# Slot tables computed inside the mixing stage, and the second expert matrices fetched once per slot

## What was changed

The routing stage is gone. Its DVE instructions are now `place_slots`, which DVE runs at the end of its part of the mixing stage, as soon as the last `ends` are set; SyncE writes the filler rows from the mixing stage as well, while POOL may still be scattering rows. Some of its temporaries now lie in the tile `at`. The resident `w2p` (8 MB for the core) and its eight loads are gone. Instead `load(i)` of the experts' stage, after the rows and `b1` of a slot, also fetches the 1 MB of W2 of that slot's expert into one of two buffers of `w2s`; from slot 2 on this waits until `down(i - 2)` is done. `down(i)` waits for its buffer. TensorE's wait for `b2_set` moves from ahead of the slots to the first `down`, ScalarE runs one small Gelu ahead of its first real work, and DVE computes `mody` after the first slot's input instead of before it.

```diff
+        NS2 = SLOTS + 2
+        amount = sb("amount", [P, E])
+        over = at[:, 1].rearrange("p t d -> p (t d)")[:, 0:E * NT].rearrange("p (e n) -> p e n", e=E)
...
+        past, come, inside, row = (at[:, 0].rearrange("p t d -> p (t d)")[:, i * NS2 * E:(i + 1) * NS2 * E]
+                                   .rearrange("p (n e) -> p n e", e=E) for i in range(4))
...
-        W2_IN_MIX = 6
...
-                def load_weights(e):
-
-                    sp.dma_start(g.w2p[:, e, :, :, :].rearrange("p s k n -> p s (k n)"), g.w2_rows[e]
-                                 ).then_inc(g.w2_in, 16)
-
...
-                    for e in range(n * W2_IN_MIX // NCH, (n + 1) * W2_IN_MIX // NCH):
-                        load_weights(e)
-
-                sp.wait_ge(scattered, 16 * NT)
-                for e in range(W2_IN_MIX, E):
-                    load_weights(e)
+
+                sp.wait_ge(tails_set, 1)
+                for e in range(E):
+                    r = sp.value_load(tails[0:1, e:e + 1], min_val=e * REGION, max_val=e * REGION + NTOK)
+                    sp.dma_start(g.sorted_h[bass.ds(r, TS), :].rearrange("(n p) d -> p n d", p=P),
+                                 g.filler[:].unsqueeze(1).to_broadcast([P, NB, ROW])).then_inc(tails_out, 16)
                 for i in range(NX):
                     sp.wait_ge(x1_out[i], 16 * len(range(i, NCH, NX)))
+                sp.wait_ge(tails_out, 16 * E)
...
+                def place_slots():
+
+                    def link(ins):
+                        link.n += 1
+                        ins.then_inc(dve, 1)
+                        v.wait_ge(dve, link.n)
+                    link.n = 0
+                    nc.vector.tensor_copy(tails[:], g.ends[:]).then_inc(tails_set, 1)
+
+                    link(nc.vector.tensor_tensor(amount[:], g.ends[:], region, ALU.subtract))
+                    link(nc.vector.tensor_tensor(over, amount[:].unsqueeze(2).to_broadcast([P, E, NT]),
+                                                 g.const[:, C_THR:C_THR + NT].unsqueeze(1).to_broadcast([P, E, NT]),
+                                                 ALU.is_gt))
...
+                    nc.vector.tensor_scalar(g.expert[:], exp_f[:], float(E - 1), None, ALU.min)
...
+                    nc.vector.tensor_scalar(g.start[:], some[:], float(FILL), None, ALU.add)
...
+                v.wait_ge(placed, NCH * PLACED)
+                place_slots()
...
-def stage_route(nc, g):
-    with ExitStack() as ctx:
-        sb, pb, sem = open_stage(nc, ctx)
-        NS2 = SLOTS + 2
-        amount = sb("amount", [P, E])
...
-        with nc.Block() as block:
-            @block.sync
-            def _(sp):
-                sp.wait_ge(tails_set, 1)
-                for e in range(E):
-                    r = sp.value_load(tails[0:1, e:e + 1], min_val=e * REGION, max_val=e * REGION + NTOK)
-                    sp.dma_start(g.sorted_h[bass.ds(r, TS), :].rearrange("(n p) d -> p n d", p=P),
-                                 g.filler[:].unsqueeze(1).to_broadcast([P, NB, ROW])).then_inc(tails_out, 16)
-                sp.wait_ge(tails_out, 16 * E)
-
-            @block.vector
-            def _(v):
-                def link(ins):
-                    link.n += 1
-                    ins.then_inc(dve, 1)
-                    v.wait_ge(dve, link.n)
-                link.n = 0
-                nc.vector.tensor_copy(tails[:], g.ends[:]).then_inc(tails_set, 1)
...
         mody = sb("mody", [P, B, D])
         ht = sb("ht", [P, 2, NB, ROW])
         b1c = sb("b1c", [P, 2, FC])
+        warm = sb("warm", [P, 1])
         number = sb("number", [P, 2, NB])
         index = sb("index", [P, 2, NB], i32)
         batch = sb("batch", [P, B, NB])
...
         ge = sb("ge", [P, FC, TS])
         gp2 = sb("gp2", [P, 2, 2, FC, TS], fp16)
         ys = sb("ys", [P, 2, NB, D])
+        w2s = sb("w2s", [P, 2, 2, FC, D], fp16)
         ps_x = pb("ps_x", [P, KC, TS])
         ps_1 = pb("ps_1", [P, NB1, Q, TS])
         ps_y = pb("ps_y", [P, NB, CH])
...
             sem("x_turned"), sem("x_hi"), sem("x_lo"), sem("f_done"), sem("g_done"), sem("g_hi"), sem("g_lo"),
             sem("y_done"), sem("y_copied"))
         y_out = [sem(f"y_out{i}") for i in range(2)]
+        w2_in = [sem(f"w2_in{i}") for i in range(2)]
         xg_in = [sem(f"xg_in{i}") for i in range(2)]
         steps, holds = sem("steps5"), sem("holds")
         numbered, prepared, y_ready, xg_set = sem("numbered5"), sem("prepared"), sem("y_ready5"), sem("xg_set")
...
                     e = sp.value_load(g.expert[0:1, i:i + 1], min_val=0, max_val=E - 1)
                     sp.dma_start(b1c[:, u, :], g.b1_cols[bass.ds(e, 1)].rearrange("a p n -> p (a n)")
                                  ).then_inc(h_in[u], 16)
+                    if i >= 2:
+                        sp.wait_ge(y_done, NB * (i - 1))
+                    sp.dma_start(w2s[:, u, :, :, :], g.w2_rows[bass.ds(e, 1)].rearrange("a p s (k n) -> p (a s) k n", n=D)
+                                 ).then_inc(w2_in[u], 16)
 
                 load(0)
                 sp.wait_ge(zeroed, 1)
...
                     load(i)
                 for u in range(2):
                     sp.wait_ge(h_in[u], 32 * len(range(u, SLOTS, 2)))
+                    sp.wait_ge(w2_in[u], 16 * len(range(u, SLOTS, 2)))
 
             @block.gpsimd
             def _(gp):
...
                 def down(i):
 
                     e = pe.value_load(g.expert[0:1, i:i + 1], min_val=0, max_val=E - 1)
+                    pe.wait_ge(w2_in[i % 2], 16 * (i // 2 + 1))
+                    if i == 0:
+                        pe.wait_ge(b2_set, 1)
                     for n in range(NB):
                         if i:
                             pe.wait_ge(y_copied, (i - 1) * NB + n + 1)
...
                                 pe.wait_ge(g_lo, i * NQ + f // Q + 1)
                             for h, w in ((0, 0), (0, 1), (1, 0)):
                                 mm = nc.tensor.matmul(ps_y[:, n, 0:D], gp2[:, i % 2, h, f, n * P:(n + 1) * P],
-                                                      g.w2p[:, bass.ds(e, 1), w, f, :].rearrange("p a n -> p (a n)"),
+                                                      w2s[:, i % 2, w, f, :],
                                                       start=False, stop=(f == FC - 1 and h == 1))
                         mm.then_inc(y_done, 1)
 
                 turn_in(0)
                 pe.wait_ge(ones_set, 2)
-                pe.wait_ge(b2_set, 1)
-                pe.wait_ge(g.w2_in, 16 * E)
                 for i in range(SLOTS):
                     up(i)
                     if i + 1 < SLOTS:
...
                     act.wait_ge(x_turned, i + 1)
                     nc.scalar.activation(hp[:, i % 2, 0, :, :], ps_x[:], ACT.Copy, scale=scale_of(S_H)).then_inc(x_hi, 1)
 
+                nc.scalar.activation(warm[:], g.filler[:, 0:1], ACT.Gelu)
                 high_in(0)
                 for i in range(SLOTS):
                     for q in range(NQ):
...
                         nc.vector.tensor_tensor(ys[:, u, n, :], ys[:, u, n, :], xg[:, u, n, :], ALU.add
                                                 ).then_inc(y_ready, 1)
 
+                turned_in(0)
                 nc.vector.tensor_scalar(mody[:], g.mod[:, :, 3, :], scale_of(S_OUT), None, ALU.mult).then_inc(mody_set, 1)
-                turned_in(0)
                 v.wait_ge(b2_in, 16)
                 nc.vector.tensor_scalar(b2s[0:3], b2s[0:3], g.ffn[0:3, S_B2:S_B2 + 1], None, ALU.mult).then_inc(b2_set, 1)
                 v.wait_ge(mody_set, 1)
...
         g.start = sb("start", [P, SLOTS + 2], i32)
         g.numbered = sem("numbered")
         g.parts_out = [sem(f"parts_out{i}") for i in range(NPARTS)]
-        g.mix_in, g.w2_in = sem("mix_in"), sem("w2_in")
+        g.mix_in = sem("mix_in")
         g.ones_in = [sem(f"ones_in{i}") for i in range(2)]
         g.loaded = [sem(f"loaded{i}") for i in range(2)]
         g.ffn = sb("ffn", [P, 7])
...
             g.parts = buffer("parts", [P, NPARTS, 2, CH], fp16)
             if 1 in stages: stage_qkv(nc, g)
             if 2 in stages: stage_attention(nc, g)
-        g.w2p = sb("w2p", [P, E, 2, FC, D], fp16)
         with ExitStack() as mid:
             g.h2 = mid.enter_context(nc.sbuf_tensor("h2", [P, NT, ROW], fp32))
             if 3 in stages: stage_mix(nc, g)
-            if 4 in stages: stage_route(nc, g)
         if 5 in stages: stage_experts(nc, g)
```

More of the change, by code:

```diff
@@ L1297, in stage_mix @@
         x1_v = g.x1_rows.rearrange("(n t p) d -> n p t d", p=P, t=TPC)
+        NS2 = SLOTS + 2
+        amount = sb("amount", [P, E])
+        over = at[:, 1].rearrange("p t d -> p (t d)")[:, 0:E * NT].rearrange("p (e n) -> p e n", e=E)
+        tiles = sb("tiles", [P, E])
+        cum = sb("cum", [P, 2, E])
+        first = sb("first", [P, E])
+        shift = sb("shift4", [P, E])
+        past, come, inside, row = (at[:, 0].rearrange("p t d -> p (t d)")[:, i * NS2 * E:(i + 1) * NS2 * E]
```

(33 more changed lines are left out.)

## The computation

```python
sa, ca, ga, sb, cb, gb = modulation(c)
h = layernorm(x) * (1 + ca) + sa
x = x + ga * (softmax(causal(q @ k.T * scale + alibi)) @ v @ W_o.T)      # q, k, v from h @ W_qkv.T
h = layernorm(x) * (1 + cb) + sb
expert_idx = argmax(einsum('bsd,de->bse', h, Wg) + bg)
y = gelu(h @ W1[e] + b1[e]) @ W2[e] + b2[e]                              # for e = expert_idx of the token
x = x + gb * y
```

## The kernel as it stood

| | us |
|---|---|
| median of 3 runs | 1309.88 (1306.58 to 1313.77) |
| the profiled execution's own time | 1310.71 |
| its span in the profile | 1308.6 |
| busy: PE, DVE, ACT, POOL | 1154.8, 964.0, 886.7, 543.6 |
| mean granted TensorE clock | 0.937 of full speed |
| transfers over the span | 120.54 MB, 92 GB/s |

### One profiled run, no edit

The page is one execution under the profiler, slowest core; times in us unless marked ns, Lnnn a source line. Parts: engine busy times, 40 slices in busy tenths (PEclk is TensorE's granted clock), DMA queues, the critical chain, the costliest instruction groups (busy, mean ns, idle before and its releaser), DMA issues. The chain is left out here.

```text
span 1308.6 us, 26932 instructions
## 1 busy us (share of the span) xinstructions
PE 1154.8 (88%) x9544; PEld 583.9 (45%) x9544; DVE 964.0 (74%) x1588; ACT 886.7 (68%) x1773; POOL 543.6 (42%) x887
## 2 busy tenths in 40 slices
PE   7969588899999999999999999996991499999995
PEld 4535222332333333333333332321870399999994
DVE  5645698898899999999989999930692266666663
ACT  4655146688788888888888888885660366666662
POOL 3000034455555746656666410200384134444443
PEclk9989588899899999999999999998995699999998
DMA  9996601151141241342421400001994212212210
GB/s 315 308 238 185 139 5 37 38 103 58 55 93 53 70 91 38 86 80 70 87 75 38 75 6 6 10 10 38 279 331 175 65 57 65 72 57 65 64 50 1
DMA packets 97763, 120.54 MB, mean 92 GB/s; under 512 B 30869, under 2 KB 81305, under 8 KB 96414
## 3 DMA queue, kind: packets, MB, share of 16 engines
q1 hardware_dynamic: 91682, 106.20, 30.4%
q0 software_dynamic: 5952, 12.62, 2.9%
HBM read 84.19 MB, written 37.99 MB: 93 GB/s over the span
## 5 line engine op out<-in xcount | busy, mean ns | idle before, releaser
L1154 DVE TENSOR_REDUCE part<-ps_s 128x2 f32<-128x1024 f32 (+2 forms) x576 | 636.5, 1158 | 62.6 <-PE ps_s L1019 41.8
L1116 ACT ACTIVATE pr<-ps_w 128x512 f32<-128x512 f32 (+2 forms) x1152 | 579.0, 578 | 136.6 <-PE ps_w L1044 129.7
L1044 PE MATMUL ps_w<-qh,kh 53*128 53x512 f16 (+3 forms) x1280 | 333.1, 357 | 21.3 <-DMA qh<-mrow 12.6
L1064 PE MATMUL ps_o<-pr,vall 128*32 128x512 f32 (+3 forms) x2560 | 306.4, 552 | 0.3
L1019 PE MATMUL ps_s<-kh,qh 51*128 51x512 f16 (+3 forms) x1280 | 268.9, 363 | 30.6 <-DVE part L1154 21.9
L1044 PEld LDWEIGHTS ps_w<-qh,kh 53*128 53x128 f16 x1280 | 96.8, 95 | 276.7 <-ACT pr L1116 222.9
L1199 POOL TENSOR_SCALAR_AFFINE_SELECT pr<-pr 128x512 f32<-128x512 f32 x128 | 80.3, 638 | 198.7 <-ACT pr L1116 197.9
L1237 POOL TENSOR_SCALAR wst<-wst,ffn 128x256 f32<-128x256 f32 x128 | 118.4, 925 | 100.3 <-ACT pr L1116 98.8
L1846 ACT ACTIVATE ge<-ps,b1c,ffn 128x256 f32<-128x256 f32 x184 | 92.6, 553 | 88.3 <-PE ps L1795 88.3
L1868 DVE SCALAR_TENSOR_TENSOR gp<-ge,ffn,gp 128x512 f16<-128x512 f32 x92 | 70.5, 766 | 98.1 <-ACT gp L1849 98.1
L1795 PE MATMUL ps<-hp,w1p 128*128 128x256 f16 x1104 | 127.9, 277 | 7.1 <-DVE hp L1861 3.7
(11 more groups left out here) (212 smaller groups left out, 1116.0 us busy)
## 6 DMA issues: line engine op xcount, KB each, us to landing
w1p<-in_w_dram SPq DMA_DIRECT2D x8, 1024.0 KB, 7.9
w1p<-in_w SPq DMA_DIRECT2D x8, 1024.0 KB, 10.1
qk_rows<-parts SPq DMA_DIRECT2D x64, 128.0 KB, 2.9
wst<-in_w_dram SPq DMA_DIRECT2D x16, 512.0 KB, 4.4
wst<-in_w SPq DMA_DIRECT2D x16, 512.0 KB, 3.4
w_rows<-parts SPq DMA_DIRECT2D x16, 512.0 KB, 3.3
w2p<-w_rows SPq DMA_DIRECT2D x8, 1024.0 KB
qh<-qk_rows SPq DMA_DIRECT2D x48, 128.0 KB
```

Of the source, the lines that this page charges most:

```text
L1044: mm = nc.tensor.matmul(ps_w[:, bank, n * w:(n + 1) * w], kh[r % 2][row:row + R_ALL, j % 2, kb * P:(kb + 1) * P], qh[r % 2][row:row + R_AL ...
L1064: mm = nc.tensor.matmul(ps_o[HW * j:HW * (j + 1), col:CH], vall[:, b * (S // P) + kb, at:at + HW], pr[:, (r * NS + s) % NPR, j, col:CH], s ...
L1116: nc.scalar.activation(pr[:, gs % NPR, j:j + h, col:CH], ps_w[:, n % NW, 0:h * w].rearrange("p (h q) -> p h q", h=h), ACT.Exp, scale=exp_s ...
L1154: nc.vector.tensor_reduce(into, ps_s[:, at % 2, :, 0:h * n].rearrange("p b (h k) -> p b h k", h=h), AX.X, ALU.max).then_inc(s_read, 1)
```

## Forecast, written ahead of the run

The prediction saw two places that matter: the gap, where no large engine works, and the slots, which TensorE fills without a pause. From 1310 us, less 17 gained in the gap, plus 24 lost in the slots: 1317 us, range 1290 to 1340.

## Timing with the edit

Run time went up by 3.8%.

| | before | after |
|---|---|---|
| median, us | 1308.9 (4 runs, 1306.58 to 1313.77) | 1358.28 (4 runs, 1348.57 to 1367.95) |
| profiled execution's own time, us | 1310.71 | 1348.57 |
| span in the profile, us | 1308.6 | 1346.8 |
| time from one `turn_in` to the next, us (mean of the last 20) | 11.13 | 13.92 |
| first matmul of mixing to third `turn_in`, us | 131.4 | 118.1 |

The kernel takes 1.0377 times as long, 95% interval 1.031 to 1.0445. The profiled execution is the quickest of the four, so what follows accounts for 38 us of slowdown; the median is 49 us slower.

A forecast was written before the change was run, and what follows sets the result against it.

The forecast's parts named there:

- both places: The gap between mixing and experts, where no large engine works, and the slots, which TensorE fills without a pause.
- 17 us gained in the gap: Between mixing and experts: 15 us from starting tables and filler writes earlier, plus most of 1.79 us from moving `b2_set`'s wait.
- 24 us lost in 20 slots: Experts' slots: the next slot's rows land after `up(i)` ends, a stall of 1.2 us in each of 20 slots.
- the pause of 1.2 us in a slot: End of `up(i)`: rows landing 6.4 us after `down` ends, needed at 5.24 us, stall TensorE 1.2 us.
- 6.4 was forecast: Slots: rows issued 1.3 us after `down` ends, 2.6 us to land alone, 2.5 us more for the megabyte.
- The mechanism: Slots: rows of slot i + 1 go behind W2's 1 MB on the same queue, which costs up to 3.2 us.
- 2.5 us more to the rows' landing: Slots: delay from the megabyte in front, up to 3.2 us by loads of x, less what has drained.
- 15 was forecast: Gap: the experts' stage begins about where routing began, or 1 us sooner as two w2p issues go: 15 us gained.
- up to 1.8: First slot: the wait for `b2_set` that leaves `up(0)` accounts for most of 1.79 us.
- only the last scatters would hold the stage: Gap: with tables and filler writes started in the 18 us of idle DVE, nothing but the last scatters delays the experts.
- mixing itself would not gain from the absent W2 loads: Mixing stage: held by its engines, so nothing expected from the absent w2p loads.
- The other side: Slots: megabyte drains fast enough or lets small loads through, rows and `b1` land within 5.24 us: 1293 us; chance of faster 0.35.

## Review

### Why the prediction was wrong

The prediction was 1317 us, in a range of 1290 to 1340; the kernel took 1358.28. It had the direction, both places and the sign of each. Its sum was: 17 us gained in the gap between mixing and experts, 24 us lost in 20 slots.

**The main cause.** In each slot the single wait of SyncE for `down(i - 2)`, put in for W2's buffer, also stands ahead of the asking for the next slot's rows and `b1`, and the megabyte of W2 is asked for just before them. All of it then passes through the same transfer engines while TensorE works off the 5.24 us of `up(i)` (the slot's products with W1; `turn_in`, the transposes of the next slot's rows, comes behind it), and `b1` lands some 7.3 us after `up` began. TensorE pauses in each of 20 slots, and a slot takes 13.92 us instead of 11.13. Both conditions are needed. With the rows asked for before the wait the kernel took 1297.63 us, with the wait kept and the megabyte put behind the rows 1300.41, and with the megabyte in front but no wait (a third buffer) 1292.88; in the last TensorE never paused.

**The step that failed: the pause of 1.2 us in a slot, 24 us in all.** The loss is 2.79 us in a slot, 55.7 us in the profiled execution. The trace splits it in three.

First, the pause itself is 2.02 us on average, 0.8 more than forecast (counted from 5.24 us after `up` began, where the transposes followed before). The rows, the normalised tokens of the next slot, landed about when the prediction said: asked for 1.6 us after `down` ended, they landed 4.5 us later (median), at 6.1 us where 6.4 was forecast. What the sum left out is `b1`, 4 KB that SyncE asks for 1.2 us after the rows and that takes 4.2 to 4.4 us to land in this crowd, against 1.9 to 2.0 before. The sum took the rows for the last of the slot's loads.

Second, each pause is followed by a restart that the sum had no term for: from the first transpose of `turn_in` to the first matmul of `down` it takes 0.86 us in most slots, 0.85 to 1.03 in all, instead of 0.44. The four transposes account for little of it (0.66 us from first start to last end, 0.60 before). That is 0.43 us in a slot. Why TensorE starts slowly isn't shown; between the two stand its read of the slot's expert and its waits for W2 and for the copy of the slot before out of `ps_y`, and no run took them out.

Third, in four of the 20 slots the granted clock was lower behind the pause (0.60 of full speed from 1057.7 to 1061.8 us, in part at 1.2 and in part at 2.4 GHz), and the first 24 matmuls of `down` took 4.1 to 4.3 us instead of 2.62. That is 6.6 us in all, 0.33 in a slot. Before, the clock stood at 1.00 from the third `turn_in` on.

**The mechanism was half right.** The prediction had the rows "behind" the megabyte "on the same queue". The queue doesn't matter. With the megabyte asked for by ScalarE on its own queue, 0.04 us ahead of the rows, the rows still landed after 5.7 us and the kernel took 1364.54 us, its interval overlapping the change's. What it got right is that the bytes count: the loss in a slot was 2.79 us with 1024 KB in front, 1.60 with 512 KB and 0.31 with none. The prediction's term for it, 2.5 us more to the rows' landing (taken from a load of x behind a load of W2), was too high for the rows, which landed 1.9 us later than before (4.5 against 2.6; 3.6 with 512 KB), and near for `b1`, 2.3 us later over the whole stage (4.2 against 1.9; 3.3 with 512 KB). The Trainium skill, "DMA: Bandwidth & Descriptors", section "Issuing engines are not separate DMA queues", says that transfers started by any engine end up on the same 16 DMA engines and interleave there; the run on the other queue agrees (the rows landed 5.7 us after the asking for the megabyte, on one queue or two). By the fit in the same page's section "Anatomy of one DMA — SWDGE (gpsimd) path", which is for GpSimd's queue, a megabyte takes 2.4 us beyond the fixed part (an estimate, 1,048,576 bytes at its 436 GB/s); on SyncE's queue the megabyte in front, asked for 1.2 us before the rows, cost them 1.9 us and `b1` 2.3.

**The other term: 17 us gained in the gap.** Right in kind, a little too high: 13.3 us in the profiled execution, counted from the first matmul of mixing to the third `turn_in`. The first slot's rows were asked for 9.2 us after the last scatter instead of 21.1, a gain of 11.9 where 15 was forecast; from there to the third `turn_in` it took 24.4 us instead of 25.9, a gain of 1.5 where the prediction had up to 1.8. With the tables moved alone and W2 resident the kernel took 1295.55 us against 1311.71, a gain of 9 to 18 us by its interval. The shortfall is where the prediction said that only the last scatters would hold the stage. The filler writes now run beside them and are waited for as well: in that run SyncE was free 6.3 us after the last scatter was asked for, against 2.8 before. No run separated the two. That mixing itself would not gain from the absent W2 loads was right: first matmul to last scatter took 84.5 us both times.

**The other side.** The prediction's strongest way to a gain was that rows and `b1` still land within the 5.24 us, at 1293 us. That time is what the runs with the rows asked for early measured (1292.88 and 1297.63); the condition for it just didn't hold in the order that the change chose.

**What stays open.** The four runs of the changed kernel spread over 19 us (1348.57 to 1367.95), of the kernel before over 7. Only the one of 1348.57 us has a trace, but each has a mean granted clock: 0.943 at 1348.57 and 1353.05 us, 0.932 at 1363.51 and 0.930 at 1367.95. With the clock at 2.4 or 1.2 GHz, the last two spent some 32 and 38 us more at the lower level than the first, and if TensorE was busy through it they lost some 16 and 19 us by it (an estimate); they were 15 and 19 us longer. Where in the kernel it fell isn't known. The pauses weren't even either. In the five slots whose `turn_in` began between 1099 and 1161 us TensorE's idle time in the trace is 2.4 to 2.8 us, in the others 0.95 to 2.2, and with 512 KB in front the long ones came in about the same slots; no run says why. Rows and scatters of GpSimd's queue (0.45 MB in a slot) fall into the same crowded 6 us; no run took them out, so their share of the delay wasn't measured.

### What to carry to other kernels

A wait that an in-order issuing engine makes for one buffer delays every transfer asked for behind it. Ask for what the critical engine needs next before the wait, and for the large prefetch after; here that reordering alone turned 3.8% slower into about 1.1% faster. When pricing a deadline, follow the transfer of the group that is asked for last, however small it is, and add a restart for each pause. Here, moving the big load to another queue didn't take it out of the way.

### What the runs showed of the hardware that was not expected

- A load of 4 KB is as exposed as one of 257 KB: `b1` took 1.9 us alone and 5.3 us (median, 6.4 at most) beside a megabyte that another engine had asked for 1.2 us earlier on another queue.
- After pauses of about 1 to 3 us TensorE doesn't resume at full pace: from the first of the four transposes to the next matmul behind them it took 0.85 to 1.03 us instead of 0.44. The cause isn't shown.
- The granted clock fell in kernels with short pauses: it was 0.97 over the slots (1040 to 1309) with TensorE paused 2 us in every 14, 0.99 over 1040 to 1260 with 512 KB in front, and 1.00 over 1040 to 1260 in the kernels in which TensorE was never or hardly paused. It fell in four slots, behind pauses of 1.99, 2.18, 2.62 and 2.78 us of idle time, and stayed at full speed behind others of 2.42, 2.54 and 2.76 us, so the length of the last pause alone doesn't decide it.
